# Four-image attention, convolution and scan block: scan by half images beside the next image's attention, transposed attention scores, both scan products on GpSimd

### Which function is being tuned?

```python
qkv = einsum('oc,bchw->bohw', w_qkv, x)              # layer 0: 4 heads of 32
attn = softmax(einsum('bhdi,bhdj->bhij', q * SCALE, k), axis=-1)
out = w_out @ einsum('bhij,bhdj->bhid', attn, v) + b_out
...
out = 0.5 * (conv3x3(sign(x), sign(w)) - conv_prod)  # layer 1
out = conv3x3(sign(x), (sign(w1) + sign(w2)) / 2) * alpha  # layer 2
...
xin, z = split(layernorm(x) * ln_g + ln_b @ W_in)    # layer 3: D_INNER 256, N_STATE 16
xc = silu(causal_conv4(xin) + conv_b)
dt = softplus(dbl[..., :8] @ W_dt + b_dt)            # dbl = xc @ W_x = [rank 8, B 16, C 16]
def step(h, inp):                                    # over the 1024 positions
    h = exp(dt_t[:, :, None] * A) * h + dt_t[:, :, None] * b_t[:, None, :] * x_t[:, :, None]
    return h, einsum('bdn,bn->bd', h, c_t)
out = ((ys + xc * D_skip) * silu(z)) @ W_out
```

### What does the change do?

The kernel is written anew around one list of steps (`order_of_work`) that every engine walks. The scan goes by half images: a turn is 512 positions, and its 16 units each take 32 channels by 8 states; the last column of the first half is kept in `carry` as the start of the second. During the 32 slots of image j's two turns, the same engines do the second half of G of image j, the whole attention of image j+1, and G of image j+1 up to its first half. Both products of a unit are on GpSimd (128x1024 each, from broadcasts of dt, dt*x, B and C that DMA loads from DRAM). Attention first computes scores with queries on partitions only for their maxima (`mx`, float32, 512 keys each), folds the maxima into three bf16 pieces, turns them into rows, and then computes transposed scores (`st`, keys on partitions) with the negative maximum added by a second product; the exponential lands ready for the sum with v, and the row sums come from products with ones (`pv`). No probabilities are transposed or copied. The taps of the causal convolution are folded into `w_in` and run on TensorE; the centring product replaces a mean and a subtraction.

```diff
...
+def early_a(j):
+    steps = [("A", j, s, w) for s, w in (("sum", 1.3), ("mean", 1.6), ("var", 1.0), ("xn", 1.2))]
+    steps += [("A", j, (n, m), 0.9) for n in "qkv" for m in range(2)]
+    steps += [("A", j, ("mx", 0, c, kh, h), 0.7) for c in range(QCHUNKS) for kh in range(2) for h in range(HEADS)]
+    return steps + [("A", j, ("fold", 0), 2.5)]
+def late_a(j):
+    steps = []
+    for qh in range(2):
+        for k in range(CHUNKS):
+            for pair in range(2):
+                steps.append(("A", j, ("st", qh, k, pair), 1.5))
+                if qh == 1 and k == 1:
+                    steps.append(("A", j, ("proj", 0) if pair == 0 else ("add", 0), 0.3))
+                if qh == 0:
+                    steps += [("A", j, ("mx", 1, k // 2, k % 2, h), 0.5) for h in (2 * pair, 2 * pair + 1)]
+            if k > 0:
+                steps.append(("A", j, ("pv", qh, k - 1), 0.5))
+            elif qh == 1:
+                steps.append(("A", j, ("pv", 0, CHUNKS - 1), 0.5))
+                steps.append(("A", j, ("norm", 0), 0.5))
+        if qh == 0:
+            steps.append(("A", j, ("fold", 1), 2.5))
+    return steps + [("A", j, ("pv", 1, CHUNKS - 1), 1.5), ("A", j, ("norm", 1), 2.0),
+                    ("A", j, ("proj", 1), 1.0), ("A", j, ("add", 1), 0.5)]
+def first_g(j):
+    return [("G", j, s, w) for s, w in (
+        ("l1_mean", 1.6), ("products", 1.2), (("l1", 0), 1.8), (("l1", 1), 1.8), ("l2_mean", 1.6), (("l2", 0), 1.5),
+        (("l2", 1), 1.5), ("mean", 1.8), ("var", 1.2), ("xs", 1.2), ("centre", 1.8), ("squares", 1.4), ("ln_var", 1.8),
+        ("ln_rstd", 2.0), ("ln_out", 1.4), ("lnp", 1.2))]
+def half_g(j, m):
+    return [("G", j, (s, m), w) for s, w in (
+        ("z1", 1.0), ("z0", 0.5), ("x", 7.0), ("silu", 5.0), ("dbl", 2.0), ("bc", 0.2), ("dt", 1.8),
+        (("soft_a", 0), 1.2), (("soft_b", 0), 1.2), (("soft_c", 0), 1.2), (("soft_b", 1), 1.5),
+        (("soft_c", 1), 1.2), ("store", 0.5))]
...
+def order_of_work():
...
+    work = spread(early_a(0) + late_a(0), -200, -100)
+    work += spread(first_g(0) + half_g(0, 0), -100, -3.7)
+    work += spread(early_a(1), -95, -20)
+    work += [(-190.0 + 7 * n, "S", 0, n) for n in range(11)]
+    for j in range(IMAGES):
+        base = j * SLOTS_B
+        ready = base + 5.6
+        work += spread(half_g(j, 1), base + (1.4 if j else 0.3), ready)
+        if j + 1 < IMAGES:
+            if j > 0:
+                work += spread(early_a(j + 1), base + 0.3, ready)
+            work += spread(late_a(j + 1), ready, base + 19.0)
+            work += spread(first_g(j + 1) + half_g(j + 1, 0), base + 19.0, base + 28.3)
+    for turn in range(2 * IMAGES):
+        base = turn * UNITS_B
+        for n in range(UNITS_B):
+            hf, t, qp = unit_of(n)
+            u = base + n
+            if n % 4 == 0:
+                for ti in range(2):
+                    work.append((u - 3.6, "B", turn, ("rep", hf * 4 + t + ti)))
+            if n in (0, 2):
+                work.append((u - 3.55 if n == 0 else u - 3.4, "B", turn, ("bc", qp)))
+            work.append((u - 1.5, "B", turn, ("input", n)))
+            for i in range(2):
+                work.append((u + 0.5 * i - 0.55, "B", turn, ("decay", n, i)))
+                work.append((u + 0.5 * i, "B", turn, ("scan", n, i)))
+            work.append((u + 1.0, "B", turn, ("weigh", n)))
+            if turn % 2 == 0:
+                work.append((u + 0.97, "B", turn, ("carry", n)))
+            if n % 2 == 1:
+                work.append((u + 2.0, "B", turn, ("sum", n // 2)))
+        work.append((base + 7 + 2.3, "B", turn, ("gate", 0)))
+        work.append((base + 15 + 2.3, "B", turn, ("gate", 1)))
+        work.append((base + 15 + 2.4, "B", turn, "project"))
+        work.append((base + 15 + 2.8, "B", turn, "out"))
+    return sorted(work, key=lambda s: s[0])
+WORK = order_of_work()
...
+        def banks_of(j, step):
+            if j == 0:
+                return (S0, S1, S2, D0, D1)
+            early = kind(step) in "qkv" or step == ("fold", 0) or (step[0] == "mx" and step[1] == 0)
+            if early:
+                return (D0, D1, YB) if j == 1 else (S0, S1)
...
+                               ALU.mult).then_inc(pool_ready, 1)
...
+            def b_step(turn, step):
...
+                    pool.tensor_tensor(inp[:, (turn * UNITS_B + n) % 3, :, :],
+                                       rep[tile % 4][:, 1, :].unsqueeze(1).to_broadcast([128, 2, HALF]),
+                                       bc[slot][:, 0, :, :], ALU.mult).then_inc(input_ready.sem, 1)
...
+                    pool.tensor_tensor(weighted[:, at % 4, :, :], state[:, at % 3, :, :], bc[slot][:, 1, :, :],
                                        ALU.mult).then_inc(weighted_ready.sem, 1)
-                    if following is not None:
...
+                    _, qh, k, pair_ = step
+                    for h in (2 * pair_, 2 * pair_ + 1):
+                        if k >= 2:
+                            act.wait_ge(pv_done.sem, pv_done.at(j, (qh, k - 2)))
+                        elif qh == 1:
+                            act.wait_ge(pv_done.sem, pv_done.at(j, (0, CHUNKS - 2 + k)))
+                        act.wait_ge(ex_scored.sem, ex_scored.at(j, (qh, k, h)))
+                        act.activation(probs[:, k % 2 * HEADS + h, :], bank_of[j, ("ex", qh, k, h)],
+                                       ACT.Exp).then_inc(ex_taken.sem, 1)
...
+                if kind(step) == "mx":
+                    _, qh, c, kh, h = step
+                    pe.wait_ge(a_act.sem, a_act.at(j, ("k", kh)))
+                    bank = bank_free(j, step, step)
+                    head = slice(h * DH, (h + 1) * DH)
+                    at = (qh * QCHUNKS + c) * 128
+                    pe.matmul(bank, q_sb[head, at:at + 128], k_sb[head, half(kh)], start=True,
...
+                    last.then_inc(turned.sem, 1)
+                if kind(step) == "st":
+                    _, qh, k, pair_ = step
+                    pe.wait_ge(rows_ready.sem, rows_ready.at(j, qh))
+                    two = (2 * pair_, 2 * pair_ + 1)
+                    for h in two:
+                        head = slice(h * DH, (h + 1) * DH)
+                        pe.matmul(bank_free(j, step, ("ex", qh, k, h)), k_sb[head, k * 128:(k + 1) * 128],
+                                  q_sb[head, half(qh)], start=True, stop=False)
+                    for h in two:
+                        head = slice(h * DH, (h + 1) * DH)
...
+                        pe.wait_ge(g_dve.sem, g_dve.at(j - 1, ("dt1", 1)))
+                    if k == 0:
+                        pe.wait_ge(a_act.sem, a_act.at(j, ("v", 1)))
+                    pe.wait_ge(ex_taken.sem, ex_taken.at(j, (qh, k, HEADS - 1)))
+                    for bank, sums in ((PV, False), (SUM, True)):
+                        for h in range(HEADS):
+                            head = slice(h * DH, (h + 1) * DH)
...
+                if kind(step) == "x":
+                    m = step[1]
+                    if m == 0 and j == 0:
+                        pe.wait_ge(pool_ready, POOL_SETUP)
+                    for hf in range(DHALVES):
+                        for k in range(TAPS):
+                            at = k * D_INNER + hf * C
+                            last = pe.matmul(acc[:, hf, :], p("taps")[:, at:at + C], lnp[:, m * HALF + k:(m + 1) * HALF + k],
+                                             start=(k == 0), stop=(k == TAPS - 1))
+                        done(last)
...
...
-                    v = s - 2
-                    pe.wait_ge(probs_ready.sem, probs_ready.at(j, v))
-                    for g in range(2):
-                        if v > 0:
-                            pe.wait_ge(turn_taken.sem, turn_taken.at(j, (v - 1, g)))
-                        for k in range(4):
-                            last = pe.transpose(turn[:, g, k * 128:(k + 1) * 128],
-                                                probs[:, v % 3, (4 * g + k) * 128:(4 * g + k + 1) * 128], ident)
-                        last.then_inc(turned.sem, 1)
...
-                    for k in range(CHUNKS):
-                        for h in heads:
-                            last = pe.matmul(heads_out[h * DH:(h + 1) * DH, 0:128], v_t[:, k, h * DH:(h + 1) * DH],
-                                             probs_t[:, c % 2, h, k, :], start=(k == 0), stop=(k == CHUNKS - 1))
...
+                    for i in range(2):
+                        for ti in range(2):
+                            at = turn * UNITS_B + 2 * pair_ + ti
+                            last = pe.matmul(YB[(t + ti) * 32:(t + ti + 1) * 32, :], p("sum_states"), weighted[:, at % 4, i, :],
+                                             start=False, stop=(pair_ % 2 == 1 and i == 1))
                     last.then_inc(summed.sem, 1)
...
+                if kind(step) == "mx":
+                    _, qh, c, kh, h = step
+                    dve.wait_ge(mx_scored.sem, mx_scored.at(j, step[1:]))
```

(195 more changed lines are left out.)

1474 lines of the change are left out of this document (568 added, 906 removed).

### What does the profiler show before the change?

One profiled execution on the slowest core, in us unless ns is written; L12 is line 12 of the kernel. 1 busy time (PEld: TensorE's weight loads), 2 busy tenths in 40 slices (PEclk: granted clock), 3 DMA queues, 4 the chain that ended last, 5 costly groups with the idle time before them and its releaser, 6 DMA issues. The chain is left out here.

```text
span 1188.7 us, 14281 instructions
## 1 busy us (share of the span) xinstructions
PE 760.6 (64%) x4819; PEld 369.5 (31%) x4856; DVE 849.2 (71%) x937; ACT 585.2 (49%) x949; POOL 310.2 (26%) x152
## 2 busy tenths in 40 slices
PE   3499588983256679996066678989055577305556
PEld 1277455552012136554011225646011112101111
DVE  2266356783699965876399986778389997638997
ACT  4488447783244427686144436787134342413332
POOL 2010000000366610000156630000145460015654
PEclk9699999997687899999577899999578788657788
DMA  6510700002321600002321520001321000132100
GB/s 245 139 42 15 154 7 2 1 37 95 127 110 46 155 20 2 1 2 88 141 92 77 122 61 5 1 1 57 132 94 73 0 1 18 62 132 93 67 0 18
DMA packets 28028, 75.30 MB, mean 63 GB/s; under 512 B 1968, under 2 KB 8112, under 8 KB 27696
## 3 DMA queue, kind: packets, MB, share of 16 engines
q1 hardware_dynamic: 27952, 74.34, 18.8%
HBM read 57.56 MB, written 16.78 MB: 63 GB/s over the span
## 5 line engine op out<-in xcount | busy, mean ns | idle before, releaser
L660 ACT ACTIVATE bank<-shared,minus_a 128x512 f32<-128x512 f32 x256 | 175.8, 691 | 363.7 <-DVE conv L1253 151.5
L487 POOL TENSOR_TENSOR probs<-conv,c_rep 128x1024 f32<-128x1024 f32 x84 | 198.8, 2368 | 271.6 <-DVE conv L1253 232.8
L1227 DVE TENSOR_TENSOR t_buf<-shared,bank 128x1024 f32<-128x1024 f32 x128 | 153.4, 1198 | 104.4 <-DMA shared<-scan_dram 104.4
L1062 DVE TENSOR_REDUCE neg_max<-bank 128x1 f32<-128x1024 f32 x128 | 156.0, 1221 | 84.0 <-PE bank L773 83.3
L931 PE MATMUL bank<-probs,par 128*32 128x512 f32 x512 | 192.4, 704 | 24.6 <-POOL probs L487 24.5
L585 ACT ACTIVATE probs<-bank,neg_max 128x1024 f32<-128x1024 f32 x128 | 144.4, 1128 | 66.8 <-DVE neg_max L1062 64.9
L574 ACT ACTIVATE shared<-bank 128x512 f32<-128x512 f32 x256 | 139.3, 602 | 63.6 <-PE bank L791 63.3
L907 PE MATMUL bank<-bc_parts,select 96*128 96x512 bf16 x64 | 28.9, 548 | 214.4 <-DVE t_buf L1227 214.4
L791 PE MATMUL bank<-par,probs 128*128 128x128 f32 x1024 | 135.4, 276 | 10.7 <-ACT shared L574 10.6
L791 PEld LDWEIGHTS bank<-par,probs 128*128 128x128 f32 x1024 | 119.4, 142 | 41.0 <-ACT shared L574 9.5
L498 POOL TENSOR_TENSOR u<-dt,xc 128x1024 f32<-128x1024 f32 x4 | 10.8, 2695 | 442.1 <-DVE dt L1211 442.1
(11 more groups left out here) (152 smaller groups left out, 879.5 us busy)
## 6 DMA issues: line engine op xcount, KB each, us to landing
shared<-scan_dram SPq DMA_DIRECT2D x64, 512.0 KB
shared<-parts_dram SPq DMA_DIRECT2D x64, 256.0 KB, 7.3
parts_dram<-bc_work SPq DMA_DIRECT2D x16, 384.0 KB, 3.1
scan_dram<-dt SPq DMA_DIRECT2D x8, 512.0 KB, 4.1
scan_dram<-u SPq DMA_DIRECT2D x8, 512.0 KB, 9.1
shared<-raw_dram SPq DMA_DIRECT2D x1, 3392.0 KB, 13.8
x_in<-x_dram SPq DMA_DIRECT2D x4, 512.0 KB, 17.4
out_dram<-u SPq DMA_DIRECT2D x4, 512.0 KB, 2.6
```

Of the source, the lines that this page charges most:

```text
L487: pool.tensor_tensor(weighted[:, n % 3, :], states[n % 3], c_rep[:, q, :], ALU.mult).then_inc(weighted_ready.sem, 1)
L660: act.activation(decay[(2 * n + m) % 3], replica[:, hf, 0, t, m * HALF:(m + 1) * HALF], ACT.Exp, scale=minus_a[:, tile * QUADS + q:tile * ...
L1062: dve.tensor_reduce(neg_max[:, s:s + 1], flat(scores[s % 2]), AX.X, ALU.max, negate=True).then_inc(max_ready.sem, 1)
L1227: dve.tensor_tensor(db_u[:, n % 3, :], replica[:, hf, 1, t, :], flat(b_rep), ALU.mult).then_inc(input_ready.sem, 1)
```

### What were the times without the change?

| | |
|---|---|
| time, median of 3 (lowest to highest) | 1195.08 us (1193.68 to 1197.6) |
| profiled execution, span | 1188.7 us |
| PE / PEld busy | 760.6 us (64%) / 369.5 us (31%) |
| DVE / ACT / POOL busy | 849.2 us (71%) / 585.2 us (49%) / 310.2 us (26%) |
| L907, L900 PE (select products for B and C) | 28.9 and 9.8 us |
| L791 PE (transposes of probabilities, 1024) | 135.4 us busy, 276 ns each |
| L772, L773 PE (bf16 score products) | 86.3 and 99.9 us busy |
| L1062 DVE (row maxima, 128x1024, 128 of them) | 156.0 us busy, 1221 ns each |
| L574 ACT (copies of turned probabilities, 256) | 139.3 us busy, 602 ns each |
| L585 ACT (exponentials, 128x1024, 128 of them) | 144.4 us busy, 1128 ns each |
| mean granted TensorE clock | 0.845 |

### What was predicted before the run?

An image was to cost its fullest engine's need plus stalls, 195 us with three engines near 150. Summed: 235 us to the first scan, 585 for three images, 145 last scan, 10 tail: about 975 us, range 880 to 1090.

### Did it help?

The kernel now needs 15.8% more time.

The changed kernel takes 1382.13 us (median of 4, 1379.56 to 1389.72) against 1195.68 us: the ratio is 1.158, with a 95% interval of 1.154 to 1.162. It is slower by 186 us, where a gain of 220 was forecast.

What follows compares the result with a forecast made beforehand.

Steps and rivals of the forecast that it cites:

- the scan and the attention would lie over one another: Two stretches of about 135 us per image: overlapped, an image costs its fullest engine's need plus stalls, instead of 270 us.
- VectorE and GpSimd would then need about 150 us each per image: GpSimd: 64 products, about 145 us, plus four small ones, 150; VectorE: 64 scans (80 us), maxima and front, about 150.
- TensorE would need about 180 us per image: TensorE per image: 175 us of products, 35 with v and ones, 25 bf16; 235 serial, about 180 if heads overlap.
- a float32 product of 512 columns costs 0.75 us: Price for TensorE's 128 score products per image and other products, taken from 192.4 us for 256 in the old kernel.
- an image would take 195 us: Each full image, with three engines near 150 us and lists in fixed order; three full images take 585 us.
- The edges: Start and end of the run: 235 us to the first scan; the last image's scan 145 us and tail 10.
- The named way to a slower kernel: Float32 score products don't overlap; scan, chain and attention block each other: 275 us per image, 1215 us; slower 0.06.

### Why was the prediction wrong?

The main cause: TensorE bounds the stretch in which an image's scan and the next image's attention lie over one another, and the separate maximum pass overloads it. The change put 64 float32 products of 32 rows per image on TensorE only to find maxima, and 64 bf16 ones to add them in. Most of the 64 for the maxima ran one after another, at a granted clock of 0.68 in their turn. With the pass left out the kernel took 1079 us instead of 1382, 116 us less than the kernel before. The pass so cost 303 us, more than the whole loss of 186; that figure also holds its maxima on VectorE (45 us per image). With only TensorE's part made cheaper, by storing q and k in bf16, the kernel took 1191 us, 191 less.

- **That the scan and the attention would lie over one another, and that VectorE and GpSimd would then need about 150 us each per image: right.** They were busy 153.4 and 153.6 us of image 1. The product on GpSimd took 2.35 us, within the 2.0 to 2.4 taken from the kernel before.
- **That TensorE would need about 180 us per image: wrong, and this is the step that failed.** It was busy 274 us. The prediction added up 235 us, called that the time without overlap, and took 55 off for heads that overlap. But the 0.75 us per float32 product behind the 235 came from sums over states that already overlapped: in the kernel before, 512 records of 704 ns each fit into 192.4 us. The transposed scores, of which products of two heads ran side by side, cost 0.75 us per product as they are (47.8 us for 64), so nothing was left to take off. In the maximum pass heads overlapped in few places: thirteen records took 10.99 us, 0.845 us each, where four others took 1.13 us; six records of the transposed scores took 1.14 us. Why most products of the maximum pass ran one by one was not tested; each needs a PSUM bank that VectorE must first have read, and there were two or three banks in turn.
- **That a float32 product of 512 columns costs 0.75 us: too low for the maximum pass, 1.27 us.** Beside the missing overlap it is the clock: the price came from a kernel whose clock was 0.85. In the turn that holds these products the granted clock was 0.68, though TensorE was busy 170 of its 188 us; in the next turn, where it was busy 104 of 150 us, it was 0.80. With the same products taken over 128 rows instead of 32 the clock of this turn was 0.92, the product 1.03 us, and the kernel 56 us faster. The prediction had no term for the clock.
- **That an image would take 195 us, 15 more than TensorE's share: too little.** In five versions TensorE was idle 64 to 82 us per image, whether it was busy 151 us or 274, and the image was its busy time plus that. So even with the right load of 274 us the image would have been forecast 49 us short of its 338. Most of the idle time is in the second turn (46 us of 150 in the changed kernel, 41 of 122 in the fastest version), where the convolutions and the front of the scan run as a chain of small steps through all engines. That this chain is its cause is read from the traces and not shown; no run changed the chain.
- **The edges were nearly right.** 255 us to the first scan where 235 were forecast, and 168 for the last image with its tail where 155 were. Of the miss of 407 us, 371 lie in images 0 to 2 (956 instead of 585).
- **The named way to a slower kernel was right in one half, and its price and its chance were too low.** It had score products that do not overlap and lists that block each other at 275 us per image and 1215 us. The first half came true for the maximum pass; the clock of 0.68 was not in it. The images took 337, and it was given 0.06.

The rivals: the products on GpSimd are not the cause. With the maximum pass left out GpSimd kept its 154 us per image and the kernel still took 303 us less; with the input product moved back to VectorE it took 1395 us, 13 more. The fixed order of the lists is not the cause of the loss either: with q and k in bf16 every step, wait and list is the same and only TensorE's passes are shorter, and the kernel took 1191 us, level with the kernel before. (It multiplies rounded values, so it serves as a probe and not as a kernel to keep.)

With both the maximum pass left out and q and k in bf16 it took 987 us, close to the 975 forecast for the kernel as it is. That the two numbers meet is chance: its image 1 takes 220 us where 195 were forecast, and its first scan starts at 167 us instead of 235.

Whether the overlap of scan and attention gains anything by itself is not shown. The kernel without the maximum pass is 116 us faster than the kernel before, but it also leaves out the row maxima that the kernel before computes. What is shown is what the overlap was loaded with: TensorE's work per image went from 183 us (two stretches of 135 us, 90 and 93) to 274.

### What carries over to other kernels?

Before two stages are laid over each other, add up the load of every engine in the sum of both, each at its serial price, and count on overlap inside an engine only where a trace shows it for the same form of product. Check first whether the row that a price is taken from already overlaps: if count times mean duration is far above the busy time (here 360 us in 192), it does, and the overlap must not be taken off twice. A second pass of the same product, done only to get a maximum, was paid in full here, on the engine that had become the bound: without it TensorE's busy time fell by 87 us per image and the image by 85. And to find that engine in a packed profile, shorten one engine's work without touching order or waits (here by a data type): if the time follows for the most part (here 57 us of the 75 taken off per image), it is the bound.

### What did the runs show of the hardware?

- A busy TensorE was not given its full clock: 0.68 in a turn with 170 of 188 us busy, 126 of them on the score products of 32 rows, 0.92 when the maximum products in it used 128 rows, with order, count and waits the same. The turn with more rows at work was the shorter one, 159 us instead of 187.
- GpSimd's product of 128x1024 float32 took 2.35 us beside scans and maxima on VectorE, and 3.09 us on average when VectorE also ran products of two SBUF tensors; one of those took up to 3.1 us itself, where their median was 1.20.
